# Causal attention: one exponential over two score chunks, scores issued in twos, turns and mix of a pair kept together

### Which function is being tuned?

```python
# x: (1, 2048, 128); layers 0 to 2 and both feed-forward parts are left out here
...
    def _L3_attn_ref(x, Wq, bq, Wk, bk, Wv, bv, proj):
        # 16 heads of 64, 2048 tokens
        scale = jnp.sqrt(jnp.asarray(dh, x.dtype))
        q = jnp.einsum('bse,hde->bhsd', x, Wq) + bq[None, :, None, :]
        k = jnp.einsum('bse,hde->bhsd', x, Wk) + bk[None, :, None, :]
        v = jnp.einsum('bse,hde->bhsd', x, Wv) + bv[None, :, None, :]
        causal = jnp.triu(jnp.ones((s, s), bool), 1)
        scores = jnp.einsum('bhsd,bhtd->bhst', q, k) / scale
        scores = jnp.where(causal[None, None], -jnp.inf, scores)
        att = jax.nn.softmax(scores, axis=-1) / scale
        z = jnp.einsum('bhst,bhtd->bhsd', att, v)
        z = z.reshape(b, s, h * dh)
        return z @ proj
...
    x = x + _L3_attn_ref(_layernorm(x, axis=-1), L3_attn_Wq, ...)
    x = x + _L3_ffn_ref(_layernorm(x, axis=-1), L3_ffn_gate_w, ...)
```

### What does the change do?

A block order in which the two heads of a pair alternate; scores placed in the order in twos; the side work grouped so that the two turns of a pair and the mix behind them stand together. `together(n)` joins two neighbouring chunks of a unit where their banks are neighbours too and the second isn't the first of the ring again, and one exponential with one accumulated sum covers both. The projection is done once for a pair of heads, over 256 columns. The value bias isn't added to the values any more: its product with the output matrix, times 0.125, is added to x ahead of the attention.

```diff
-    blocks = [(p, q, s) for p in range(8) for s in range(2) for q in range(NC)]
+    blocks = [(p, q, s) for p in range(8) for q in range(NC) for s in range(2)]
     n_units = 4 * len(blocks)
...
                 p, q, s = blocks[b - 1]
-                if q == NC - 1:
-                    late_now.append(("project", 2 * p + s, 0))
+                if q == NC - 1 and s == 1:
+                    late_now.append(("project", p, 0))
         late = late_now
...
             p, q, s = blocks[b]
-            local = 4 * (NC * s + q) + i
+            local = 4 * (2 * q + s) + i
             if p < 7 and 8 <= local < 8 + FILLS:
...
             q = blocks[(n + 1) // 4][1]
-            lists.append([((j + 0.25) / (q + 1), 2, ("score", n + 1, j)) for j in range(q + 1)])
-        lists.append([(m / max(1, len(side)), 0, e) for m, e in enumerate(side)])
+            lists.append([((j // 2 * 2 + 0.2) / (q + 1), 2, ("score", n + 1, j)) for j in range(q + 1)])
+        groups = []
+        for e in side:
+            if groups and e[0] in ("turn", "mix") and groups[-1][-1][0] == "turn":
+                groups[-1].append(e)
+            else:
+                groups.append([e])
+        lists.append([((m + 0.5) / len(groups), 0, e) for m, g in enumerate(groups) for e in g])
         order += [e for _, _, _, e in sorted((at, kind, m, e) for lst in lists for m, (at, kind, e) in enumerate(lst))]
     return blocks, order
-def causal_attention(k, wq, wk, wv, proj, pair_columns, unscale, masks, bv):
+def causal_attention(k, wq, wk, wv, proj, pair_columns, unscale, masks):
...
              ("staged", [P, 2, CH], F32), ("halves", [P, 2, 2, CH], F16), ("tops", [P, 2, 4], F32), ("raw", [P, 2], F32), ("neg_max", [P, 2], F32), ("total", [P, 16, 4], F32), ("sums", [P, 2, 4], F32),
-             ("inv", [P, 2, 4], F32), ("shares", [P, 2, CH], F32), ("z", [P, 16, P], F32)]
+             ("inv", [P, 2, 4], F32), ("shares", [P, 2, CH], F32), ("z", [P, 2, 16, P], F32)]
     with phase(nc, names, tiles) as (scored, part_max, raw_max, halved, split, stacked_even, stacked_odd, maxed, exped, bank_filled, copied_v, copied_s, mixed, totalled,
...
             return CH if j < blocks[n // 4][1] else P * (n % 4 + 1)
+
+        def together(n):
+
+            q, out = blocks[n // 4][1], []
+            j = 0
+            while j <= q:
+                two = j < q and chunk_index[(n, j)] % S_BANKS != S_BANKS - 1 and chunk_index[(n, j + 1)] == chunk_index[(n, j)] + 1
+                out.append((j, 2 if two else 1))
+                j += out[-1][1]
+            return out
+
+        def alike(b):
+
+            counts = [len(together(4 * b + i)) for i in range(4)]
+            starts = [i for i in range(4) if i == 0 or counts[i] != counts[i - 1]]
+            return [(i, end, counts[i]) for i, end in zip(starts, starts[1:] + [4])]
+
+        def totals_through(b):
+            return sum(len(alike(n)) for n in range(b + 1))
         def first_query(b, kt):
...
-                            pe.wait_ge(weighed, NC * (e[1] + 1))
+                            pe.wait_ge(weighed, 2 * NC * (e[1] + 1))
                             for j in range(16):
-                                mm = pe.matmul(bank[:, 0:P], proj[:, j, :], z[:, j, :], start=(j == 0), stop=(j == 15))
+                                mm = pe.matmul(bank[:, 0:2 * P], proj[:, j, :], z[:, :, j, :], start=(j == 0), stop=(j == 15))
                         mm.then_inc(bank_filled, 1)
...
                         b = n // 4
+                        parts = together(n)
+                        if j not in [first for first, _ in parts]:
+                            continue
+                        place = [first for first, _ in parts].index(j)
+                        chunks = parts[place][1]
                         act.wait_ge(maxed, n + 1)
...
                         if b >= 4 and n % 4 == 0 and j == 0:
-                            act.wait_ge(totalled, b - 3)
-                        c, w = chunk_index[(n, j)], width(n, j)
+                            act.wait_ge(totalled, totals_through(b - 4))
+                        c, w = chunk_index[(n, j)], CH * (chunks - 1) + width(n, j + chunks - 1)
                         h = 2 * blocks[b][0] + blocks[b][2]
-                        act.activation(probs[:, b % 2, n % 4, CH * j:CH * j + w], k.bank(c % S_BANKS, w), ACT.Exp,
-                                       scale=unscale[:, h:h + 1], bias=neg_max[:, n % 2:n % 2 + 1], accum_out=total[:, n % 16, j:j + 1]).then_inc(exped, 1)
+                        at = CH * (c % S_BANKS)
+                        act.activation(probs[:, b % 2, n % 4, CH * j:CH * j + w], k.psum[:, at:at + w], ACT.Exp,
+                                       scale=unscale[:, h:h + 1], bias=neg_max[:, n % 2:n % 2 + 1],
+                                       accum_out=total[:, n % 16, place:place + 1]).then_inc(exped, chunks)
                     elif e in side_index and engine_of[side_index[e]] == "s":
...
                         at = 4 * b % 16
-                        dve.tensor_reduce(sums[:, b % 2, :], total[:, at:at + 4, 0:q + 1], AX.X, ALU.add).then_inc(totalled, 1)
-                        dve.wait_ge(totalled, b + 1)
+                        for first, end, count in alike(b):
+                            dve.tensor_reduce(sums[:, b % 2, first:end], total[:, at + first:at + end, 0:count], AX.X, ALU.add).then_inc(totalled, 1)
+                        dve.wait_ge(totalled, totals_through(b))
                         if b >= 2:
...
                         p, q, s = blocks[b]
-                        h = 2 * p + s
-                        if h >= 1 and q == 0:
-
-                            dve.wait_ge(bank_filled, side_index[("project", h - 1, 0)] + 1)
-
-                        dve.scalar_tensor_tensor(out=z[:, :, 32 * q:32 * (q + 1)].rearrange("p j r -> p r j"),
+                        if p >= 1 and q == 0 and s == 0:
+
+                            dve.wait_ge(bank_filled, side_index[("project", p - 1, 0)] + 1)
+
+                        dve.scalar_tensor_tensor(out=z[:, s, :, 32 * q:32 * (q + 1)].rearrange("p j r -> p r j"),
                                                  in0=k.bank(7).rearrange("p (r j) -> p r j", j=16), scalar=0.125,
...
                                 dve.wait_ge(mixed, mixes_through(8 * (p - 1) - 1))
-                            ins = dve.tensor_tensor(
-                                k.scratch[:, 2 + p % 2, CH * (tile - QK_TILES):CH * (tile - QK_TILES + 1)].rearrange("p (t d) -> p t d", t=4),
-                                bank.rearrange("p (t d) -> p t d", t=4),
-                                bv[:, P * p:P * (p + 1)].unsqueeze(1).to_broadcast([P, 4, P]), ALU.add)
+                            ins = dve.tensor_copy(k.scratch[:, 2 + p % 2, CH * (tile - QK_TILES):CH * (tile - QK_TILES + 1)], bank)
                         elif e[0] == "turn":
...
                         else:
-                            xs = k.xpad[:, 1 + P * e[1]:1 + P * (e[1] + 1)]
-                            ins = dve.tensor_tensor(xs, xs, bank[:, 0:P], ALU.add)
+                            xs = k.xpad[:, 1 + 2 * P * e[1]:1 + 2 * P * (e[1] + 1)].rearrange("p (s r) -> p s r", s=2)
+                            ins = dve.tensor_tensor(xs, xs, bank[:, 0:2 * P].rearrange("p (s r) -> p s r", s=2), ALU.add)
                         ins.then_inc(copied_v, 1)
-def scale_heads(k, wq, wk, columns, pair_columns, unscale, masks):
+def scale_heads(k, wq, wk, columns, pair_columns, unscale, masks, proj, bv):
     nc = k.nc
...
         with nc.Block() as block:
...
             def _(pe):
+                pe.transpose(k.bank(4, 16, 64), bv[:, :], k.mat("ident")[0:16, 0:16]).then_inc(bv_turned, 1)
                 pe.wait_ge(squared, 2)
...
                 pe.transpose(k.bank(2, 32), top[:, :].to_broadcast([32, P]), k.mat("ident")[0:32, 0:32]).then_inc(laid, 1)
+                pe.wait_ge(bv_copied, 1)
+                for j in range(16):
+                    mm = pe.matmul(k.bank(3, 16), proj[0:64, j, :], bv_t[:, :], start=(j == 0), stop=(j == 15))
+                mm.then_inc(folded, 1)
             @block.scalar
...
                 dve.memset(ones[:, :], 1.0).then_inc(ones_set, 1)
+                dve.wait_ge(bv_turned, 1)
+                dve.tensor_copy(bv_t[:, :], k.bank(4, 16, 64)).then_inc(bv_copied, 1)
                 dve.tensor_copy(masks[:, 0, :], k.mat("ident")).then_inc(rounded, 1)
...
                     dve.tensor_copy(pair_columns[rows, :], one).then_inc(step, 1)
+                dve.wait_ge(folded, 1)
+                dve.tensor_scalar(shift[:, :], k.bank(3, 16), 0.125, None, ALU.mult).then_inc(shifted, 1)
+                dve.wait_ge(shifted, 1)
+                for half in range(2):
+                    xs = k.xpad[:, 1 + 1024 * half:1 + 1024 * (half + 1)].rearrange("p (h r) -> p h r", r=P)
+                    dve.tensor_tensor(xs, xs, shift[:, 8 * half:8 * half + 8].unsqueeze(2).to_broadcast([P, 8, P]), ALU.add)\
```

(24 more changed lines are left out.)

### Where does the old version spend its time?

How to read it: one execution, slowest core, us unless ns; L and a number is a source line. 1 busy time by engine, 2 the same in 40 slices (tenths; PEclk the granted TensorE clock), 3 DMA queues, 4 the chain that set the end, 5 groups by cost and what they waited for, 6 DMA issues and landing times. The chain is left out here.

```text
span 3419.3 us, 44227 instructions
## 1 busy us (share of the span) xinstructions
PE 2926.1 (86%) x15557; PEld 1349.0 (39%) x15557; DVE 2066.0 (60%) x3753; ACT 1744.1 (51%) x3493; POOL 367.8 (11%) x307
## 2 busy tenths in 40 slices
PE   6447999999997897898656799899999999869999
PEld 3212222322223463373323355444554445434444
DVE  4456999999935853963462466766666666633222
ACT  4204666666674553563432555666556665632222
POOL 0320000000003412520000201011010110004000
PEclk8758999999998998999887899999999999989999
DMA  0251020000001001000021201011010110034000
GB/s 21 78 59 13 1 29 1 1 1 1 1 1 57 13 2 49 25 2 7 10 87 41 63 13 38 6 33 31 8 38 8 31 35 4 1 93 80 0 0 13
DMA packets 70576, 85.24 MB, mean 25 GB/s; under 512 B 13227, under 2 KB 55637, under 8 KB 69845
## 3 DMA queue, kind: packets, MB, share of 16 engines
q1 hardware_dynamic: 65044, 75.08, 10.1%
q10 hardware_dynamic: 5312, 7.34, 0.7%
HBM read 52.75 MB, written 4.26 MB: 17 GB/s over the span
## 5 line engine op out<-in xcount | busy, mean ns | idle before, releaser
L818 ACT ACTIVATE probs_t<-psum 128x1024 f32<-128x1024 f32 x512 | 498.0, 1021 | 337.8 <-PE psum L799 337.6
L842 DVE TENSOR_REDUCE tops<-psum 128x1 f32<-128x512 f32 x960 | 606.8, 684 | 93.6 <-PE psum L772 90.2
L1760 ACT ACTIVATE probs<-psum,neg_max,unscale_l3a 128x512 f32<-128x512 f32 (+3 forms) x640 | 452.2, 714 | 142.4 <-DVE neg_max L1806 137.6
L1797 DVE TENSOR_REDUCE tops<-psum 128x1 f32<-128x512 f32 (+2 forms) x576 | 349.9, 618 | 135.8 <-PE psum L1651 129.0
L1678 PE MATMUL psum<-mats,probs 128*128 128x128 f32 x2176 | 333.5, 278 | 22.5 <-ACT probs L1760 10.2
L772 PE MATMUL psum<-ks_l1a,qs_l1a 96*128 96x512 bf16 x960 | 335.0, 388 | 3.8 <-DVE tops L842 3.8
L799 PE MATMUL psum<-qs_l1a,ks_l1a 99*128 99x512 bf16 x1024 | 305.6, 381 | 32.2 <-DMA qs_l1a<-max_pieces 31.3
L1678 PEld LDWEIGHTS psum<-mats,probs 128*128 128x128 f32 x2176 | 249.9, 141 | 164.2 <-issue 68.7
L1626 PE MATMUL psum<-probs_t,scratch 128*64 128x512 f32 (+3 forms) x1280 | 311.7, 555 | 2.7 <-ACT probs_t L1774 2.7
L1647 PE MATMUL psum<-scratch,q_parts 128*128 128x512 f16 (+3 forms) x640 | 225.6, 352 | 70.9 <-ACT probs L1760 56.3
L1774 ACT ACTIVATE probs_t<-psum 128x512 f32<-128x512 f32 (+3 forms) x312 | 165.4, 530 | 225.3 <-PE psum L1678 224.4
(11 more groups left out here) (341 smaller groups left out, 4463.8 us busy)
## 6 DMA issues: line engine op xcount, KB each, us to landing
xpos<-in_const_xpos SPq DMA_DIRECT2D x8, 1024.0 KB, 5.8
q_parts<-halves SPq DMA_DIRECT2D x128, 64.0 KB
scratch<-halves SPq DMA_DIRECT2D x128, 64.0 KB
k_low<-halves SPq DMA_DIRECT2D x128, 64.0 KB
xe_l3f<-combine_dram SPq DMA_DIRECT2D x4, 2048.0 KB, 15.1
qs_l1a<-pieces_dram SPq DMA_DIRECT2D x36, 128.0 KB
ks_l1a<-pieces_dram SPq DMA_DIRECT2D x36, 128.0 KB
w_l2f<-in_L_ffn_w ACTq DMA_DIRECT2D x2, 2048.0 KB, 11.2
```

What stands on the lines that cost most here:

```text
L818: act.activation(probs_t[:, n % 4, :], k.psum[:, 2 * CH * (n % 2):2 * CH * (n % 2) + 2 * CH], ACT.Exp, scale=8.0 ** -0.5).then_inc(exped, 1)
L842: dve.tensor_reduce(tops[:, b % 2, m // NC, m % NC:m % NC + 1], ring_bank(e), AX.X, ALU.max)\
L1760: act.activation(probs[:, b % 2, n % 4, CH * j:CH * j + w], k.bank(c % S_BANKS, w), ACT.Exp, scale=unscale[:, h:h + 1], bias=neg_max[:, n ...
L1797: dve.tensor_reduce(tops[:, n % 2, j:j + 1], bank, AX.X, ALU.max).then_inc(part_max, 1)
```

### What were the times without the change?

| what | us |
|---|---|
| time, median of 3 runs (lowest to highest) | 3421.82 (3418.73 to 3423.14) |
| the profiled execution's own time | 3421.12 |
| span of the profiled execution | 3419.3 |
| TensorE matmuls busy | 2926.1 (86%) |
| VectorE busy | 2066.0 (60%) |
| ScalarE busy | 1744.1 (51%) |
| first to last start of the exponentials of layer 3 | 1916.0 to 3016.4 |

### What was expected?

The prediction took TensorE to bound layer 3's causal stage, so only its 93 us of gaps could be won: 3,422 less 40 won back plus 9 added (about 4 for the last projection, 5 for the bias fold) gives 3,391 us, range 3,345 to 3,432.

### Did it help?

The edit cost 1.0% of the run time.

The changed kernel takes 3,455.76 us (median of 4 runs, 3,443.37 to 3,458.53) against 3,420.28 us (3,409.02 to 3,423.14) for the kernel before on the same chip: ratio 1.0103, 95% interval 1.0082 to 1.0125. It is slower by about 35 us.

A forecast was written before the change was run, and what follows sets the result against it.

The forecast's parts named there:

- TensorE sets the pace and only its gaps can be won: Layer 3's causal stage: TensorE busy 184 of 200 us; winnable gaps 70.9 us before scores, 22.5 before transposes, together 93.
- Grouped turns and earlier bank release give back 40 of the 93 us of gaps: Causal stage: banks free sooner, and turns kept with a mix cover copies; nearly half of TensorE's 93 us returns, 40 us.
- Double exponentials take 150 us off ScalarE and free the last bank sooner: Causal stage: some 200 merges, 1,964 ns becoming about 1,225, save ScalarE about 150 us; last bank free 0.7 to 1.5 us sooner.
- Block order: Causal stage: no gain counted; only the slow case charges 4 us in each of 8 small blocks.
- the slow case: Causal stage: later bank release, 0.3 us on 128 large units, plus 4 us in 8 small blocks; 3,457 us; slower 0.23.
- The fold of the bias ahead of the stage and the last projection behind it, 9 us: Around the causal stage: bias matmuls and two VectorE passes ahead, about 5 us; uncovered last projection, about 4 us more.
- Projection at equal cost: Projection matmuls on TensorE, 119 ns each: half as many with twice the columns cost about the same.

### Why was the prediction wrong?

The measured time is 3,455.76 us, slower by 35 us where 3,391 us was forecast. The main cause is the order within a unit (128 queries of a head, up to four score chunks). With scores placed in twos and the side work in groups, TensorE comes to a score before the exponential that frees its bank, and to a turn (the transposes of one set of probabilities) or a fill of the next heads before the copy that frees its side bank. Putting only the old order within a unit back, with the double exponentials kept, took the kernel to 3,389.4 us, 0.9947 of the kernel before (interval 0.9923 to 0.9972), and the attention stage, from the first to the last maximum of a unit, from 1,125.6 to 1,070.2 us.

- *TensorE sets the pace and only its gaps can be won.* Right for what was lost: its busy time in the stage fell by 7 us, its idle time rose by 34.5, though 71 us of work left ScalarE. It isn't the whole of what could be won: with only the block order, the joint projection and the folded bias left of the change, its idle time fell by 31.5 us and its busy time by 14.7.
- *Grouped turns and earlier bank release give back 40 of the 93 us of gaps.* This step failed, with the wrong sign. The prediction held that keeping two turns and a mix together would cover the copies out of the side banks, and that banks would come free sooner. In the stage TensorE's waits for those copies rose from 9.9 to 40.5 us, and its waits for exponentials before scores from 56.3 to 81.7 us. With the old order within a unit back they were 10.7 and 57.1 us. The argument looked at what stands between two turns on the same side bank, and not at the others that use the two side banks: 17 of the 40.5 us stood before fills, and 8.5 went to copies of the reciprocal sums (shares). Nor did it look at the passages from one unit to the next, where up to four scores now follow one another. It also counted as winnable 14.5 us that were one wait for a DMA transfer ahead of the stage's first maximum. The order costs 55.4 us of the stage with double exponentials and 58.9 us with single ones (1,110.9 against 1,052.0).
- *Both halves of the order.* Spreading the side work alone gave 8.5 us of the stage back, spreading the scores alone 10.5, both 55.4. With the side work spread alone the scores in twos waited 97.4 us for exponentials; with the scores spread alone turns waited 29.3 us for the copy of the shares. While one of the two orders stays, its wait takes up much of what the other gives: spreading the side work took 21 us off the waits for copies and added 16 to those for exponentials, spreading the scores took 22 off the latter and added 10 to the former.
- *Double exponentials take 150 us off ScalarE and free the last bank sooner.* ScalarE's busy time in the stage fell by 71 us (680.1 to 608.8), half of that. The forecast took 200 merges of two exponentials into one at 0.74 us each; the runs show 224 at 0.32. It added up an exponential's 779 ns and its accumulator read's 203 ns, but the read starts about 0.66 us into a 0.78 us exponential, so two in a row take about 1.62 us (0.75 + 0.66 + 0.21) and not 1.96, a double one 1.30; a double one took 1,203 ns, where the forecast had used the 1,021 ns of an exponential in layer 1 that has no sum and no bias; and 88 of the 224 merged ones were narrower than 1,024 columns, since they end at the diagonal. By these numbers a unit's last bank comes free about 0.3 us sooner for one merge and 0.65 for two, an estimate, where 0.7 to 1.5 was forecast. The freed time was off the path, and the first bank of a pair is freed 0.43 us later (1.30 against 0.66 + 0.21): putting single exponentials back alone made the kernel 3,433.4 us, ratio 1.0059 against 1.0103, and the stage 14.7 us shorter. So this part, too, cost time rather than gave it.
- *Block order.* The prediction took no gain from it, and gave small blocks a price as part of the slow case. With only the block order, the joint projection and the folded bias left of the change, the kernel took 0.9929 of the time before; that is 24 us less, and these parts pay 10 us outside the stage, so by the ratio they gain 34 us in it; by the profiled stages (1,052.0 against 1,098.1 us) 46. Putting the old block order back into the changed kernel lengthened the profiled stage by 18.6 us. How the gain divides between block order and joint projection wasn't measured.
- *The fold of the bias ahead of the stage and the last projection behind it, 9 us.* Right: 5.5 us ahead of the stage and 4.6 us behind it. Ahead of it stand the fold's matmuls and two passes over x:

```profile
L1917 PE MATMUL psum<-bv_t,proj_l3a 64*128 64x16 f32 x32 | 7.0, 372 | 0.0
...
L1968 DVE TENSOR_TENSOR xpad<-xpad,shift 128x1024 f32<-128x1024 f32 x2 | 2.4, 1225 | 0.0
```

- *Projection at equal cost.* Right: 57.2 us of TensorE in 256 matmuls against 60.9 us in 512.
- *The slow case, 3,457 us.* The prediction's own rival had a bank asked for sooner and freed 0.24 us later, at 0.3 us in each of 128 large units, and 4 us more in each of 8 small blocks that have only a one-chunk block's turns beside them, against a gain of some 35 us. That its time is that of the result is luck. Its first mechanism is among those that the runs show, but the wait for copies wasn't in it; those 8 small blocks had 8.6 us of TensorE idle time in all, where the rival had 32 more; and what gain there was came from the block order and the joint projection. It deserved more than 23 in 100.

The profiled stages as steps: 1,098.1 less 46.1 (block order, joint projection) plus 18.2 (double exponentials) plus 55.4 (order within a unit) gives 1,125.6 us. These are differences along one row of kernels, so they add up by construction; that the sum comes out proves nothing. Of the three, the timed ratios bear out the 55.4 closely (53), and put the other two nearer to 34 and 6.

### What carries over to other kernels?

Where one engine works off a fixed list and waits in it, write out the list around the passage from one unit to the next, and for every ring of buffers add up what stands between the last producer of a buffer and the next request for it; the mean over a unit didn't show it here, and here two rings, score banks and side banks, had to be kept covered at once. Fewer, larger instructions on an engine off the path free its time but also free its buffers in lumps, and here the engine that waits for the first of them paid for that (ratio 1.0103 with, 1.0059 without). And undo coupled parts together as well as alone: here two parts gave 8.5 and 10.5 us singly and 55.4 us as a pair.

### What did the runs show that was not expected?

The accumulator read behind an exponential, 0.20 us long, starts about 0.1 us before the exponential's shown end; the next exponential starts 0.75 us after the one before it began, although the two rows add up to 0.98. Merging two chunks into one therefore saves 71 / 224 = 0.32 us, not 0.74. And the part of this kernel ahead of the stage, the same in all changed kernels, differed by up to 34 us between profiled executions: the stage began at 1,919.7 us in one and at 1,885.7 in another, which is as much as the whole effect under study. The difference lies in layer 1, where TensorE waited for two DMA transfers, 37.2 and 31.5 us in the one, 31.6 and 2.6 us in the other:

```profile
PE psum L799 <- DMA qs_l1a<-max_pieces: 31.5, 1, 31.5
```

```profile
PE psum L799 <- DMA qs_l1a<-max_pieces: 2.6, 1, 2.6
```
